# Attention, GRU and layer norm in one kernel: an own order of steps at the end of attention, pieces sent in halves, first loads from two queues, and the turned update gate in PSUM

## The diff under test

ORDER keeps its form up to the second last turn; from there last_turn lists the steps by hand: the first projection of the last batch's layer 1 comes some steps earlier, the four slots of scores of the second last batch's unit 5 follow the second projection, and the last batch's maxima come after or between them. Each piece is sent as soon as its own half (hi or lo) is there, and the mask rows of a unit are put before the wait for the pieces. At the start xin and two weights are loaded from ACT's queue, the mask from SP's, the any-key flag of batch 0 is reduced on DVE and no longer fetched from DRAM, the rows of ones are written later, and one small exponential is run ahead on ACT. In the GRU, the two halves of the transposed update gate go to PSUM (a free quarter of psR's bank and a new bank) and no longer to SBUF.

```diff
@@ -82,6 +82,7 @@
...
+        warmed = sem("warmed")
         w0_in = [sem(f"w0_in{i}") for i in range(3)]
@@ -146,7 +147,39 @@
...
             return [(name, a, it + o) for name, a, o in at_slot(s)]
-        ORDER = [step for it in range(-1, B + 3) for s in range(SLOTS) for step in at_turn(it, s) if there(step[2])]
+        SPLIT = KC * (NU - 1) + 2
+        def last_turn():
+            Y, Z = B - 2, B - 1
+            A1, B1 = LAST0 + 1, LAST1
+            st = lambda w, kc, n, b: [("score", (w, kc, i), b) for i in n]
+            top = lambda u, qb, b, n=range(4): [("max", (u, qb, i), b) for i in n]
+            one = lambda name, b, *a: [(name, a, b)]
+            def slot(w, kc, b, middle, end, past=True):
+                pw, pk = (w, kc - 1) if kc else (A1, KC - 1)
+                return st(w, kc, (0, 1), b) + (one("av", b, pw, pk) if past else []) + middle + st(w, kc, (2, 3), b) + end
+            steps = slot(A1, 2, Y, top(B1, 2, Y, (0, 1)), top(B1, 2, Y, (2, 3)) + one("back", Z, 0, 0) + one("back", Z, 0, 1))
+            steps += slot(A1, 3, Y, top(B1, 3, Y, (0, 1)), top(B1, 3, Y, (2, 3)) + one("proj", Z, "k1", 0))
+            steps += one("maxT", Y, B1) + one("av", Y, A1, KC - 1) + one("proj", Z, "k1", 1)
+            steps += slot(B1, 0, Y, [], [], past=False)
+            steps += slot(B1, 1, Y, [], one("den", Y, A1) + one("finish", Y, A1))
+            steps += slot(B1, 2, Y, [], [])
+            steps += slot(B1, 3, Y, top(A1, 0, Z, (0, 1)), top(A1, 0, Z, (2, 3)))
+            steps += one("av", Y, B1, KC - 1) + top(A1, 1, Z) + one("den", Y, B1) + one("finish", Y, B1) + top(A1, 2, Z)
+            steps += one("values", Z, 1, 0) + top(A1, 3, Z) + one("values", Z, 1, 1) + one("maxT", Z, A1)
+            steps += one("back", Y, 1, 0) + one("back", Y, 1, 1) + top(B1, 0, Z)
+            steps += slot(A1, 0, Z, top(B1, 1, Z, (0, 1)), top(B1, 1, Z, (2, 3)), past=False)
+            steps += slot(A1, 1, Z, top(B1, 2, Z, (0, 1)), top(B1, 2, Z, (2, 3)))
+            steps += slot(A1, 2, Z, top(B1, 3, Z, (0, 1)), top(B1, 3, Z, (2, 3)) + one("out", Y, 0) + one("maxT", Z, B1))
+            steps += slot(A1, 3, Z, [], one("out", Y, 1))
+            steps += slot(B1, 0, Z, [], [])
+            steps += slot(B1, 1, Z, [], one("den", Z, A1) + one("finish", Z, A1))
+            steps += slot(B1, 2, Z, [], []) + slot(B1, 3, Z, [], []) + one("av", Z, B1, KC - 1)
+            steps += one("den", Z, B1) + one("finish", Z, B1) + one("back", Z, 1, 0) + one("back", Z, 1, 1) + one("out", Z, 0) + one("out", Z, 1)
+            return steps
+        ORDER = [step for it in range(-1, B) for s in range(SLOTS if it < B - 1 else SPLIT) for step in at_turn(it, s) if there(step[2])] + last_turn()
@@ -213,11 +246,9 @@
...
         def _(sp):
-            sp.dma_start(xin[:], x[:, :, 0, :]).then_inc(xin_in, 16)
-            sp.dma_start(w0[:, 0], wq0).then_inc(w0_in[0], 16)
-            sp.dma_start(w0[:, 1], wk0).then_inc(w0_in[1], 16)
             sp.dma_start(m8[:], mask).then_inc(masks_in, 16)
             sp.dma_start(b8[:], b0.rearrange("(a n) -> a n", a=1).to_broadcast([B, 1])).then_inc(masks_in, 16)
+            sp.dma_start(mbc[:], mask[0:1, :].to_broadcast([P, T])).then_inc(mbc_in, 16)
             sp.dma_start(w0[:, 2], wv0).then_inc(w0_in[2], 16)
@@ -226,8 +257,8 @@
...
                     sp.dma_start(xin[:], x[:, :, b, :]).then_inc(xin_in, 16)
-                wait(sp, lo_ev, "proj", ("q0", 1), b - 1)
-                sp.dma_start(anyc[:], d_any[b:b + 1, :].to_broadcast([P, 1])).then_inc(anyc_in, 16)
+                    wait(sp, lo_ev, "proj", ("q0", 1), b - 1)
+                    sp.dma_start(anyc[:], d_any[b:b + 1, :].to_broadcast([P, 1])).then_inc(anyc_in, 16)
             for i, d in enumerate((wq1, wo1)):
@@ -235,25 +266,20 @@
...
             sp.wait_ge(masks_in, 64)
-            load_in(0)
...
                 sp.dma_start(to.bitcast(fp32), d_rows[0:1, 5:6, :].to_broadcast([2, n, T])).then_inc(const, 16)
-            for h in range(2):
-                ones_rows(K0[64 * h + MAXROWS[0]:64 * h + ROWS[0], :, :], HEADS[0] // 2)
-            ones_rows(K1[MAXROWS[1]:ROWS[1], :, :], HEADS[1])
-            sp.wait_ge(const, 48 + CONST)
...
                         sp.wait_ge(stacked[w], STACK[w] * b)
-                if s == "q1":
-                    sp.wait_ge(q1_ev, 4 * b + 2 * (m + 1))
-                else:
-                    wait(sp, lo_ev, "proj", (s, m), b)
                 for j, half in enumerate((hi, lo)):
+                    if s == "q1":
+                        sp.wait_ge(q1_ev, 4 * b + 2 * m + j + 1)
+                    else:
+                        wait(sp, (hi_ev, lo_ev)[j], "proj", (s, m), b)
@@ -262,14 +288,23 @@
...
                 m = half_of(w)
-                sp.wait_ge(piece_out[qs, m], 32 * (b + 1))
-                sp.wait_ge(piece_out[ks, m], 32 * (b + 1))
                 wait(sp, st_mm, "score", (w, KC - 1, 3), b - 1)
...
                 qd, kd = (d_piece[s].rearrange("j d h t -> (j d) h t") for s in (qs, ks))
+                if L == 0:
+                    for h in range(2):
+                        at, pair = 64 * h, slice(2 * g, 2 * g + 2)
+                        put(K0[at + 3 * n:at + 3 * n + 3, pair, :], d_rows[b, 0:3, :].rearrange("r (a t) -> r a t", a=1).to_broadcast([3, 2, T]))
+                        put(Q0[at + 3 * n:at + 3 * n + 3, pair, :], d_rows[b:b + 1, 3:4, :].to_broadcast([3, 2, T]))
+                else:
+                    of = slice(4 * g, 4 * g + 4)
+                    put(K1[3 * n:3 * n + 1, of, :], d_rows[b:b + 1, 0:1, :].to_broadcast([1, 4, T]))
+                    put(Q1[3 * n:3 * n + 1, of, :], d_rows[b:b + 1, 4:5, :].to_broadcast([1, 4, T]))
+                sp.wait_ge(piece_out[qs, m], 32 * (b + 1))
+                sp.wait_ge(piece_out[ks, m], 32 * (b + 1))
                 if L == 0:
@@ -278,16 +313,11 @@
...
                         put(Q0[at + n:at + 3 * n, pair, :], qd[:, of, :])
-                        put(K0[at + 3 * n:at + 3 * n + 3, pair, :], d_rows[b, 0:3, :].rearrange("r (a t) -> r a t", a=1).to_broadcast([3, 2, T]))
-                        put(Q0[at + 3 * n:at + 3 * n + 3, pair, :], d_rows[b:b + 1, 3:4, :].to_broadcast([3, 2, T]))
                 else:
-                    of = slice(4 * g, 4 * g + 4)
                     put(K1[0:2 * n, of, :], kd[:, of, :])
...
                     put(Q1[n:3 * n, of, :], qd[:, of, :])
-                    put(K1[3 * n:3 * n + 1, of, :], d_rows[b:b + 1, 0:1, :].to_broadcast([1, 4, T]))
-                    put(Q1[3 * n:3 * n + 1, of, :], d_rows[b:b + 1, 4:5, :].to_broadcast([1, 4, T]))
@@ -297,6 +327,12 @@
...
+            def constant_rows():
+                for h in range(2):
+                    ones_rows(K0[64 * h + MAXROWS[0]:64 * h + ROWS[0], :, :], HEADS[0] // 2)
+                ones_rows(K1[MAXROWS[1]:ROWS[1], :, :], HEADS[1])
+                sp.wait_ge(const, 48 + CONST)
@@ -309,8 +345,10 @@
...
                         sp.wait_ge(q1_ev, 4 * it)
-                    sp.dma_start(mbc[:], mask[it:it + 1, :].to_broadcast([P, T])).then_inc(mbc_in, 16)
+                        sp.dma_start(mbc[:], mask[it:it + 1, :].to_broadcast([P, T])).then_inc(mbc_in, 16)
                 layer(it + 1, ("q0", "k0"), 1)
+                if it == -1:
+                    constant_rows()
                 place(it + 1, 1)
@@ -391,6 +429,8 @@
...
             dve.tensor_tensor(rows8[:, 2], t8[:], rows8[:, 1].bitcast(fp32), ALU.subtract).then_inc(mo, 4)
+            dve.wait_ge(mbc_in, 16)
+            dve.reduce_max(anyc[:], mbc[:], AX.X).then_inc(anyc_in, 16)
@@ -448,6 +488,14 @@
...
         def _(act):
+            act.dma_start(xin[:], x[:, :, 0, :]).then_inc(xin_in, 16)
+            act.dma_start(w0[:, 0], wq0).then_inc(w0_in[0], 16)
+            act.dma_start(w0[:, 1], wk0).then_inc(w0_in[1], 16)
+            act.wait_ge(cleared, 1)
+            act.activation(hi["q0"][0:1, 0, 0:1], to_clear[0:1, 0:1], ACT.Exp).then_inc(warmed, 1)
+            act.wait_ge(warmed, 1)
@@ -707,6 +755,9 @@
...
+        near = gru.enter_context(nc.psum_tensor("near", [P, 512], fp32))
+        turnedZ = [x[:, P:P + 64] for x in (psR, near)]
@@ -851,8 +902,8 @@
...
                     dve.wait_ge(s_psz, t + 1)
-                    dve.transpose(trn[:, Z, 0:64], psZ[q][:, 0:64]).then_inc(s_trz[0], 1)
-                    dve.transpose(trn[:, Z, 64:128], psZ[q][:, 64:128]).then_inc(s_trz[1], 1)
+                    dve.transpose(turnedZ[0], psZ[q][:, 0:64]).then_inc(s_trz[0], 1)
+                    dve.transpose(turnedZ[1], psZ[q][:, 64:128]).then_inc(s_trz[1], 1)
@@ -897,7 +948,7 @@
...
                         a.wait_ge(s_trz[z], t + 1)
-                        a.activation(by[:, half(z), :, 2], tr[Z][:, half(z)], ACT.Sigmoid).then_inc(s_z[z], 1)
+                        a.activation(by[:, half(z), :, 2], turnedZ[z].rearrange("p (c m) -> p c m", c=H)[:, :, 0:B], ACT.Sigmoid).then_inc(s_z[z], 1)
```

## The program it belongs to

```python
# layer 0: 16 heads of 16, key mask; layer 1: 8 heads of 32, K = V = Q, mask on keys and on rows
Q, K, V = (proj(W) for W in (Wq, Wk, Wv))
att = einsum('bhqd,bhkd->bhqk', Q, K) / sqrt(Dh) + b[0]
att = softmax(att * m + (1 - m) * -1e30); y = einsum('bhqk,bhkd->bhqd', att, V)
# layer 2: GRU over 256 steps, batch 8, width 512, state starts at cond_2048
r = sigmoid(i_r + h_r); z = sigmoid(i_z + h_z); n = tanh(i_n + r * h_n)
h = (1 - z) * n + z * h
# layer 3: softmax over 8 block sums of the positions, projected, added, layer norm
x = x + L0(x, cond); x = x + L1(x, cond); x = x + L2(cond, x); x = x + L3(x, cond)
```

## Where the time went without the edit

| | before |
|---|---|
| median of 3 (lowest to highest) | 1991.92 us (1991.03 to 1993.05) |
| profiled execution, its own time | 1987.19 us |
| its span | 1985.4 us |
| PE busy | 1830.9 us (92%) |
| DVE busy | 1143.2 us (58%) |
| ACT busy | 789.8 us (40%) |
| POOL busy | 392.4 us (20%) |
| mean granted clock of PE | 0.961 of full speed |

### One profiled run, no edit

One profiled execution on the slowest core, in us unless ns is written; L12 is line 12 of the kernel. 1 busy time (PEld: TensorE's weight loads), 2 busy tenths in 40 slices (PEclk: granted clock), 3 DMA queues, 4 the chain that ended last, 5 costly groups with the idle time before them and its releaser, 6 DMA issues. The chain is left out here.

```text
span 1985.4 us, 85497 instructions
## 1 busy us (share of the span) xinstructions
PE 1830.9 (92%) x37678; PEld 1268.2 (64%) x37678; DVE 1143.2 (58%) x3363; ACT 789.8 (40%) x2195; POOL 392.4 (20%) x862
## 2 busy tenths in 40 slices
PE   5999999999999999968899999999999999999983
PEld 2333444444435344444888898888988888888861
DVE  4676676666666667332455555555555555555567
ACT  0554555655555666624222222222222222222224
POOL 0121211121111212010132222211222211222113
PEclk7996999999999999978999999999999999999995
DMA  6645352526162622140200000000000000000002
GB/s 145 223 131 138 104 142 69 161 65 182 46 178 58 179 68 92 34 150 1 115 13 13 13 13 13 5 12 13 13 13 13 4 13 13 13 12 12 5 3 85
DMA packets 65521, 127.65 MB, mean 64 GB/s; under 512 B 15545, under 2 KB 22201, under 8 KB 61556
## 3 DMA queue, kind: packets, MB, share of 16 engines
q1 hardware_dynamic: 62076, 121.35, 21.3%
q0 software_dynamic: 3072, 0.82, 0.2%
HBM read 77.56 MB, written 37.85 MB: 58 GB/s over the span
## 5 line engine op out<-in xcount | busy, mean ns | idle before, releaser
L399 DVE TENSOR_REDUCE mx<-MX 128x1 f32<-128x512 f32 x768 | 483.6, 684 | 202.4 <-PE MX L520 202.2
L947 PE MATMUL gate<-whh,state 128*8 128x128 f32 x16384 | 501.3, 273 | 39.2 <-DVE state L863 23.0
L456 ACT ACTIVATE pr<-ST 128x512 f32<-128x512 f32 x768 | 408.0, 596 | 235.8 <-PE ST L540 235.6
L947 PEld LDWEIGHTS gate<-whh,state 128*8 128x8 f32 x16384 | 427.2, 91 | 100.9 <-DVE state L863 97.2
L947 PE MATMUL pg<-whh,state 128*8 128x128 f32 x8192 | 275.6, 273 | 0.6 <-issue 0.6
L840 DVE STREAM_TRANSPOSE trn<-gate 128x128 f32<-128x128 f32 x256 | 81.2, 317 | 333.9 <-PE gate L947 333.9
L520 PE MATMUL MX<-K,Q 51*128 51x512 f32 (+1 forms) x768 | 238.7, 444 | 25.3 <-DMA Q<-d_rows 22.5
L895 ACT ACTIVATE rg<-pre 128x32 f32<-128x32 f32 x256 | 58.8, 230 | 506.8 <-DVE pre L842 506.8
L540 PE MATMUL ST<-Q,K 53*128 53x512 f32 (+1 forms) x768 | 244.3, 490 | 10.9 <-ACT pr L456 8.3
L540 PEld LDWEIGHTS ST<-Q,K 53*128 53x128 f32 (+1 forms) x768 | 99.6, 190 | 220.3 <-ACT pr L456 114.9
L947 PEld LDWEIGHTS pg<-whh,state 128*8 128x8 f32 x8192 | 227.9, 90 | 1.3 <-issue 1.3
(11 more groups left out here) (185 smaller groups left out, 1885.9 us busy)
## 6 DMA issues: line engine op xcount, KB each, us to landing
d_q<-hi_q SPq DMA_DIRECT2D x32, 256.0 KB, 3.0
d_q<-lo_q SPq DMA_DIRECT2D x32, 256.0 KB, 3.3
d_k<-hi_k SPq DMA_DIRECT2D x32, 256.0 KB, 2.9
d_k<-lo_k SPq DMA_DIRECT2D x32, 256.0 KB, 2.9
K<-d_k SPq DMA_DIRECT2D x64, 128.0 KB
Q<-d_q SPq DMA_DIRECT2D x64, 128.0 KB
K<-d_k SPq DMA_DIRECT2D x16, 512.0 KB
Q<-d_q SPq DMA_DIRECT2D x16, 512.0 KB
```

What stands on the lines that cost most here:

```text
L399: dve.reduce_max(mx[:, u, col:col + 1], bank[:, :], AX.X).then_inc(mx_red, 1)
L456: act.activation(pr[:, kc % 2, i], ST[n % 3][:, :], ACT.Exp, scale=SCALE[UNITS[w][0]]).then_inc(exped, 1)
L947: last = pe.matmul(bank[32 * j:32 * j + B, lo:hi], held[q][:, c, :], whh[:, c, o + lo:o + hi], start=first, stop=done)
```

## Measured

Change in run time: -1.1%.

The changed kernel takes 1968.37 us (median of 4, 1965.36 to 1971.5) where the kernel before takes 1991.47 us (median of 4, 1980.77 to 1993.05): ratio 0.9891, 95% interval 0.9866 to 0.9916. A second set of runs of both gave 0.9889 (0.986 to 0.9918). The profiled span went from 1985.4 to 1963.6 us, that is by 21.8 us.

The account below looks back on a forecast made before the run. The prediction took all three changed places to lie on the path: end of attention -13 us, start -6 and GRU loop -9, in all about -28 us of 1992, giving 1964 us, range 1948 to 1980.

Parts of the forecast that it names:

- End of attention: Last batch's stacked K and Q: four score slots fill PE's 12.0 us wait there; 13 us less in sum.
- later waits and the clock: End of attention: later waits are filled too and PE's clock stays up; about 5 us less.
- maxima that stand alone: End of attention: some 16 maxima come without score work beside them; about 4 us come back.
- Start: First products of K and Q: any-key flag fetch and table load leave the chain, rows of ones give part back; 6 us less.
- sending pieces in halves: Attention: sending in halves alone priced at nothing, as PE and DVE are full in mid attention.
- GRU loop: Update gate's first sigmoid, counted 256 times: 35 ns less a step, transpose's own time unchanged; 9 us less.
- The forecast's way to the other side: GRU loop: small tiles and PSUM writes add 110 ns a step, 28 us; 2001 us in all; chance of slower 0.05.

## Review

### Why the prediction was right in sum, and which term was not

The forecast was 1964 us (1948 to 1980), 28 us faster; measured were 1968.37 us and 23.1 us between the medians (21.8 us between the profiled spans). The main cause of the outcome is the hand-written order of steps at the end of attention. With the old order put back alone, PE's wait for the last batch's stacked K and Q returned (10.6 us, in the kernel before 12.0), the end of attention was 11.2 us longer in the trace, and of 22 us of gain 14 (by the medians) to 16 (by the ratios, 0.997 against 0.9891) were gone in the times. Second comes the start: with it put back alone the ratio was 0.9923, some 6 us, not quite clear of the noise in the times but seen in the trace.

- **End of attention, forecast 13 us less; the trace shows 15.1 us less, of which 11.2 us go with the order.** The mechanism was right: four score slots of the second last batch run while the last batch's operands travel, and the 12.0 us wait is gone. The forecast took 12 us for the wait, 5 for later waits and the clock, and gave 4 back for maxima that stand alone. By the runs the order removed 11.4 us of PE's waiting in all, with a new wait of 3.35 us for the row maxima's DMA already in it: the score work that fills the hole itself needs those maxima first. The clock gave nothing for the order: PE is busy 76.0 us in the stretch with the old order and 76.2 with the new. The maxima cost less than the 4 us of the forecast: from 857 to 877 us, where most of them stand, PE waited 1.3 us in all. PE was slow just there, with a granted clock of 0.74, part of it at the lower of the two levels (1.2 GHz), and four products took 2.06 to 2.31 us, nearly as long as DVE's four reductions of them (2.48 us); what the maxima would cost at the full clock no run shows. Of the other 3.9 us, 1.3 are shorter waits, which the kernel with the old order has too, and 2.6 are PE's busy time (78.5 to 76.0 us, also with the old order). That busy time goes with the start: it was 78.1 us again with the old start put back, 78.0 to 78.5 in all three traces with the old start and 76.0 to 76.3 in all five with the new one. How a change at 25 us acts on PE's speed at 900 us, no run shows; the granted clock differs there from trace to trace.
- **Start, forecast 6 us less; 6.4 us by the second unit of maxima in the first pair of traces.** The first product of K and Q came 8.3 us sooner (33.03 to 24.69), the forecast's 8, and 1.9 of it went at the second unit, whose wait grew from 1.21 to 3.12 us, as forecast in kind: the rows of ones now stand ahead of its transfers in SP's queue, and SP issues nothing for 4.2 us until they have landed. The sum hides two errors. With the whole old start put back alone (first loads, any-key flag, rows of ones), the first product came 6.2 us later (30.84 us) and the second unit 3.1 us later (40.45 instead of 37.35), so this part gives back half of what it gains and not a quarter. And 2.1 us at the first product and 1.6 at the second unit come from sending pieces in halves and mask rows ahead, which the forecast priced at nothing. The rest is within the spread of traces: the kernel before with only the GRU part changed reached the second unit at 42.55 us and not at 43.79. In the middle and at the end of attention the sending was indeed nothing: with it undone the end took 87.7 us instead of 87.4 and 87.7, and the time did not move (0.9887 against 0.9889).
- **GRU loop, forecast 9 us less: this term failed, by size.** The forecast was 35 ns less a step for the update gate's sigmoid, "with the transpose's own time unchanged". The 35 ns were close, though taken from two different operations at 128x512 (a copy from PSUM, 579 ns, and an activation from SBUF, 625 ns): the sigmoid fell from 225 to 192 ns. But the transposes, which now write PSUM, rose from 250 to 265 and from 207 to 222 ns, and the first of them lies on the same loop. The time from the first transpose's start to the scan fell by 18 ns (541 to 523) in the changed kernel, and the median step by 17 or 18 ns (3734 to 3717 or 3716) in each of the six traces with the gate in PSUM: 4.4 us over 256 steps, half of the forecast. Even that does not show in the GRU steps of the first trace before and the first after (960.4 and 961.0 us), since the trace after happened to have 68 stalled steps (more than 20 ns above the median step), worth 8.8 us, and the trace before 27, worth 3.6 us. The number of stalls is not a property of the kernel: the same changed kernel had 29 in its second trace, and with the pieces sent as before 22. It goes with where the 16 KB transfers of PE's instructions fall within the step: 302 of 344 stalled steps of all traces are among the 667 in which such a transfer ended 1.5 to 2.5 us after the step's first product, and only 42 among the other 1245. In the times the GRU part alone gave 0.9997 (0.9982 to 1.0012).
- **The forecast's way to the other side did not occur.** It was that a step gains 110 ns (a size for which the forecast gave no working) and the kernel takes 2001 us, because a root on a 32x16 tile from PSUM had taken 264 ns and the transpose might pay for writing PSUM. The root did not foretell the sigmoid, which got shorter; the transpose did pay, but 15 ns.

On the sigmoid the Trainium skill, page "VectorE: DVE Perf Modes", section "The TRN2 errata", gives ScalarE a fixed cost of 224 cycles from SBUF and 172 from PSUM. By the 1.2 GHz in the same row that is an estimate of 43 ns; the traces show 33. The Trainium skill's page "ScalarE: Activation LUTs", section "Step-by-step: what each stage is for", says that ScalarE is closer to PSUM and VectorE closer to SBUF; the transposes' 15 ns more for a write to PSUM agree with it.

What stays open: what PE waits for in a stall (that the instruction transfers cause it is a correlation that no run tested), whether the gate in PSUM adds some stalls of its own, and whether the GRU part gains the 4.4 us that the median step promises, since the times resolve no less than some 3 us.

### What to carry to other kernels

At the end of a software pipeline the work that used to cover a transfer runs out. Look there for the one wait that the steady state never shows, and move work that is already fed into it; then see what that work itself waits for. In a closed loop a cheaper read on one engine has to be netted against the dearer write on the engine that feeds it, and judged by the median step, not by one span: the stalls of one trace (2 to 9 us here) are as large as the gain.

### What the runs showed of the hardware

- The same 16 output products at the very end of attention took 3.72 us at a granted clock of 1.00 (four of the five traces with the new order) and 5.40 to 5.51 us in all three traces with the old order, where part of them ran at the lower level (0.67 in the kernel before); with the new order and the old start they took 6.42 us. PE's waits just before them are the same, whether the clock fell or not (before: 0.85 and 0.67 us; changed: 0.85 and 0.73 us), so these waits alone do not explain it.

```profile
938.70 5.51 PE L621 MATMUL MX<-w,ctxs 128*128 128x256 f32 x16 [0.67 <-ACT ctxs L498]
```

```profile
918.11 3.72 PE L669 MATMUL MX<-w,ctxs 128*128 128x256 f32 x16 [0.73 <-ACT ctxs L546]
```

- The granted clock also fell where PE was busy throughout: in the changed kernel with the old start it was 0.50 from 755.7 to 769.3 us, with PE busy 13.60 of 13.60 us and no wait longer than 0.6 us in the 10 us before. None of the other seven traces has a fall there.
- The table load of 1.28 us on ACT stands wherever its first activation stands: at 17.1 us behind a DMA before, at 2.54 us in the changed kernel, where nothing waited for it.
- One chip ran the same kernel before in 1980.69 to 1993.2 us (19 executions). Among the traces, the 255 step periods differ by up to 7.5 us at the same median step (954.4 to 961.9 us), 4.5 us of it by their stalled steps and 3.0 by their first 16 steps. So what varies in the loop between executions is of the size of a good part of the spread in the times.
